# A delta-rule layer whose two recurrences of 16 chunks become one recurrence of 32 alternating slots

**Trace summary.** The page is one execution under the profiler, slowest core; times in us unless marked ns, Lnnn a source line. Parts: engine busy times, 40 slices in busy tenths (PEclk is TensorE's granted clock), DMA queues, the critical chain, the costliest instruction groups (busy, mean ns, idle before and its releaser), DMA issues. The chain is left out here.

```text
span 4761.8 us, 65638 instructions
## 1 busy us (share of the span) xinstructions
PE 3996.9 (84%) x23616; PEld 2761.6 (58%) x23616; DVE 2528.1 (53%) x4450; ACT 1959.6 (41%) x3579; POOL 2029.1 (43%) x2036
## 2 busy tenths in 40 slices
PE   5599679679999971995899979978888888899995
PEld 2477277445767641993445545546666666655663
DVE  4352562235555558234777733268888888512223
ACT  3313422233333320222566632268888887312222
POOL 3433123332232320664233211159999999442223
PEclk9798889799999985997899989989999999999997
DMA  4551062211000042995545420011111111732224
GB/s 128 177 171 30 27 187 80 70 49 45 10 19 10 14 136 83 292 297 143 146 142 147 119 80 31 27 55 50 52 50 50 52 45 52 229 128 41 46 46 128
DMA packets 311829, 438.69 MB, mean 92 GB/s; under 512 B 69094, under 2 KB 225574, under 8 KB 307382
## 3 DMA queue, kind: packets, MB, share of 16 engines
q1 hardware_dynamic: 288870, 403.60, 27.8%
q0 software_dynamic: 22512, 30.36, 3.5%
q10 hardware_dynamic: 128, 0.52, 0.0%
HBM read 304.36 MB, written 130.03 MB: 91 GB/s over the span
## 5 line engine op out<-in xcount | busy, mean ns | idle before, releaser
L3565 POOL TENSOR_TENSOR mamba_hC<-mamba_h_t,mamba_cb 128x512 f32<-128x512 f32 x512 | 673.4, 1341 | 78.6 <-DVE mamba_h_t L3078 76.5
L3078 DVE TENSOR_TENSOR_SCAN mamba_h_t<-mamba_dA,mamba_pB 128x512 f32<-128x512 f32 x512 | 596.4, 1206 | 120.2 <-PE mamba_pB L3456 48.4
L3456 PE MATMUL mamba_pB<-ident,mamba_dBT 128*128 128x128 f32 x2048 | 327.0, 284 | 59.5 <-DVE mamba_h_t L3078 53.2
L3254 ACT ACTIVATE mamba_dA<-mamba_delta,mamba_a_neg 128x512 f32<-128x512 f32 x512 | 356.3, 712 | 18.9 <-DVE mamba_h_t L3078 18.0
L3456 PEld LDWEIGHTS mamba_pB<-ident,mamba_dBT 128*128 128x128 f32 x2048 | 238.4, 144 | 197.2 <-issue 106.5
L3465 PE MATMUL mamba_pY<-ident,mamba_hC 128*128 128x128 f32 x2048 | 317.9, 279 | 17.0 <-POOL mamba_hC L3565 15.3
L1911 POOL TENSOR_SCALAR mqa_prob<-mqa_prob,mqa_rinv 128x128 f32<-128x128 f32 (+3 forms) x256 | 136.2, 532 | 425.4 <-DVE mqa_rinv L1687 424.3
L3245 ACT ACTIVATE mamba_dBT<-mamba_eT,mamba_b_t 128x512 f32<-128x512 f32 x384 | 273.5, 713 | 0.1
L2350 DVE TENSOR_REDUCE mha_nmax<-mha_pM 128x1 f32<-128x384 f32 (+3 forms) x352 | 216.1, 635 | 106.2 <-PE mha_pM L2658 103.2
L3465 PEld LDWEIGHTS mamba_pY<-ident,mamba_hC 128*128 128x128 f32 x2048 | 245.2, 144 | 26.4 <-POOL mamba_hC L3565 25.7
L1501 POOL DMA_INDIRECT top_sum<-top_y,top_xg x71 | 110.3, 1554 | 350.2 <-ACT top_y L1290 339.8
(11 more groups left out here) (611 smaller groups left out, 9304.1 us busy)
## 6 DMA issues: line engine op xcount, KB each, us to landing
expert_w<-in_L_ffn_W SPq DMA_DIRECT2D x48, 1024.0 KB
delta_shared<-delta_w SPq DMA_DIRECT2D x64, 576.0 KB, 4.7
mamba_cb<-mamba_c SPq DMA_DIRECT2D x128, 256.0 KB, 3.2
mha_qkT<-mha_parts_d SPq DMA_DIRECT2D x96, 256.0 KB, 5.0
delta_w<-delta_wst SPq DMA_DIRECT2D x32, 576.0 KB, 2.8
expert_w<-in_L_ffn_W SPq DMA_DIRECT2D x48, 256.0 KB
top_w<-in_L_ffn_w SPq DMA_DIRECT2D x24, 512.0 KB
top_slots<-top_y SPq DMA_DIRECT2D x1, 9159.0 KB, 35.4
```

What stands on the lines that cost most here:

```text
L3078: nc.vector.tensor_tensor_scan(h_t[:, n % RH, :], dA[:, n % RA, :], pB[n % 2][:, :], 0.0, ALU.mult, ALU.add).then_inc(z["scan_ready"], 1)
L3254: nc.scalar.activation(dA[:, n % RA, :], delta[:, a % 2, ct, :], ACT.Exp, scale=a_neg[:, ct, s:s + 1])\
L3456: last = nc.tensor.transpose(pB[n % 2][:, tok(t)], dBT[:, r % RS, t, ct * P:(ct + 1) * P], c.ident[:, :])
L3565: nc.gpsimd.tensor_tensor(hC[:, n % RO, :], h_t[:, n % RH, :], cb[:, r % RC, :], ALU.mult)\
```

**Old kernel.**

| what | value |
| --- | --- |
| time, median of 3 runs | 4765.06 us (4754.83 to 4769.2) |
| span of the profiled execution | 4761.8 us |
| PE / DVE / ACT / POOL busy, whole span | 84% / 53% / 41% / 43% |
| mean granted clock of PE, whole span | 0.925 |
| delta layer, first half's x loaded to last output (about) | 0 to 930 us |

**Reference program.**

```python
def _delta_rule_chunkwise(q, k, v, beta):
    ...
    A = jnp.where(tri_strict, -(kbc @ jnp.swapaxes(kc, -1, -2)), 0.0)
    M = eye - A
    T = solve_triangular(M, jnp.broadcast_to(eye, M.shape), lower=True)
    u = T @ vc
    w = T @ kbc

    def step(S, inp):
        q_i, k_i, u_i, w_i = inp
        attn = jnp.where(causal, q_i @ jnp.swapaxes(k_i, -1, -2), 0.0)
        u_adj = u_i - w_i @ S
        o_i = q_i @ S + attn @ u_adj
        return (S + jnp.swapaxes(k_i, -1, -2) @ u_adj, o_i)
    _, o = jax.lax.scan(step, S0, (mv(qc), mv(kc), mv(u), mv(w)))
```

**Change tried.** Both halves' first phases run one after the other. Then one recurrence of 32 slots runs; slot s is chunk s // 2 of half s % 2, with a state and a state bank of its own for each half. Since the tiles of the second half overwrite those of the first, the first half's q, k and v, and the keys of both halves, are stored to DRAM and read back by chunk. In a slot the product with the state uses k itself; DVE scales it and subtracts it from v (`residue`), and one inverse multiplies the result (`inverse_times`), so that inverse times keys is no longer computed. The keys of the state update are laid into zeroed tiles, one for each sequence, so that each matmul takes 128 rows in place of 32. The identity matmuls inside the slots are gone; 10 and then 16 stay ahead of slot 0. The output pipeline works on pairs of chunks of one half.

```diff
-        uw, attn, attnT, og, otok, xtok, yn, sqo, oT = (
...
+        S_of, oT, sqo, yn0, res, otok, xtok, yn1, attnT, og, attn = (
...
+        kz = kr[:, :, :].rearrange("p (n b) d -> p n b d", b=HB)
+        a_d, k_d = dram("a", [NCH, P, 3 * D]), dram("k", [HF, NCH, P, D])
+        NS, PAIR = HF * NCH, HF * NCH // 2
...
+                def load_early(ch):
+                    if ch >= 3:
+                        sp.wait_ge(z["ua_ready"], HF * (ch - 3) + 1)
+                    sp.dma_start(early[:, ch % 3, :], a_d[ch]).then_inc(early_in[ch % 3], 16)
...
+                def load_keys(s):
+                    ch, hf = divmod(s, HF)
+                    if s >= 4:
+                        sp.wait_ge(z["ks_ps"], s - 3)
+                    for bb in range(HB):
+                        sp.dma_start(kz[lanes(bb), s % 4, bb, :], k_d[hf, ch, lanes(bb), :]).then_inc(kz_in[s % 4], 16)
...
-                        if hf and bb == 0:
-                            for i in range(2):
-                                sp.wait_ge(y_st[i], 64 * 4 * hf)
...
+                        if hf == 0 and g % 8 == 4:
+                            keep(g // 8)
+                        if hf and g in (4, 8):
+                            sp.wait_ge(z["kr_ready"], NCH // 2 * HF)
+                            keep_keys(hf, g // 4 - 1)
...
+                def residue(s):
+                    ch, hf = divmod(s, HF)
+                    if hf == 0:
+                        dve.wait_ge(early_in[ch % 3], 16 * (ch // 3 + 1))
+                    dve.wait_ge(z["kq_ps"], s + 1)
+                    link(nc.vector.tensor_tensor(by_head(res[:, s % 2, :]), by_head(bank[0][:, 0:D]),
+                                                 rqk_of[:, hf, 1, ch, :].unsqueeze(2).to_broadcast([P, H, DH]), ALU.mult))
+                    nc.vector.tensor_tensor(res[:, s % 2, :], v_of(s), res[:, s % 2, :], ALU.subtract).then_inc(z["res_ready"], 1)
+
+                def adjusted(s):
+                    dve.wait_ge(z["ua_ps"], s + 1)
+                    if s >= 2:
+                        dve.wait_ge(z["out_ps"], s - 1)
+                    nc.vector.tensor_copy(ua[:, s % 2, :], bank[5][:, 0:D]).then_inc(z["ua_ready"], 1)
...
+                def inverse_times(s):
...
+                    pe.wait_ge(z["res_ready"], s + 1)
+                    for h in range(H):
+                        last = nc.tensor.matmul(bank[5][:, cols(h)], te[hf][:, i % 2, H * (ch % 4) + h, :],
+                                                res[:, s % 2, cols(h)], start=True, stop=True)
+                    last.then_inc(z["ua_ps"], 1)
...
+                def update(s):
+                    ch, hf = divmod(s, HF)
+                    pe.wait_ge(kz_in[s % 4], 64 * (s // 4 + 1))
+                    for bb in range(HB):
+                        for h in range(H):
+                            into = (bb * KD + h // 2) * DH
+                            last = nc.tensor.matmul(bank[7 if hf else 1][half(h), into:into + DH], kz[:, s % 4, bb, cols(h)],
+                                                    ua[:, s % 2, cols(h)], start=(ch == 0 and bb == 0 and h < 2),
+                                                    stop=(ch == NCH - 2), skip_group_check=True)
+                    last.then_inc(z["ks_ps"], 1)
...
+                for _ in range(10):
+                    full_array()
+                for s in range(2):
+                    scores(s, 0)
+                    for _ in range(4):
                         full_array()
...
+                    scores(s, 1)
+                    for _ in range(4):
                         full_array()
...
+                pe.wait_ge(z["s_zero"], 1)
+                for s in range(NS + 8):
+                    if s < NS:
+                        state_times(s)
+                    if s + 2 < NS:
+                        scores(s + 2, 0)
+                    if s < NS:
+                        inverse_times(s)
+                    if s + 2 < NS:
+                        scores(s + 2, 1)
+                    if 1 <= s <= NS:
+                        output(s - 1)
+                    for p in pair_at(s, 3):
+                        out_project(p)
+                    if s < NS:
+                        pe.wait_ge(z["ua_ready"], s + 1)
+                    if s < HF * (NCH - 1):
+                        update(s)
+                    for p in pair_at(s, 2):
+                        out_turn(p)
```

More of the change, by code:

```diff
@@ L4151, in chunk, with k_of, q_of, v_of @@
             return t[part, k, ch, :]
+        def k_of(s, part=slice(0, P)):
+            ch, hf = divmod(s, HF)
+            return [k_t[part, k, ch, :] if hf else early[part, ch % 3, D + k * P:D + (k + 1) * P] for k in range(KD)]
+        def q_of(s, part=slice(0, P)):
+            ch, hf = divmod(s, HF)
+            return [q_t[part, k, ch, :] if hf else early[part, ch % 3, k * P:(k + 1) * P] for k in range(KD)]
+        def v_of(s):
+            ch, hf = divmod(s, HF)
+            return vr[:, ch, :] if hf else early[:, ch % 3, 2 * D:3 * D]
+        def pair_at(s, after):
+            p, odd = divmod(s - 4 - after, 2)
+            return [p] if not odd and 0 <= p < PAIR else []
         def half(h):
@@ new lines, in load_rows, with store_tokens @@
+                def load_rows(hf, i):
+                    if i:
+                        sp.wait_ge(z["y_out"], HF * (2 * i - 1) + hf + 1)
+                    for bb in range(HB):
+                        sp.dma_start(xtok[lanes(bb), hf, :, :], rows_of(src, hf, bb, 4 * i, 4)).then_inc(xr_in[hf], 16)
+                def store_tokens(p):
+                    m, hf = divmod(p, HF)
+                    sp.wait_ge(z["y_out"], p + 1)
+                    for bb in range(HB):
+                        sp.dma_start(rows_of(dst, hf, bb, 2 * m, 2), yn[p % 2][lanes(bb), :, :]).then_inc(y_st[p % 2], 16)
@@ L4340, in _ @@
                         sp.dma_start(wr[:, n % 3, :], w_d[g]).then_inc(w_ld[n % 3], 16)
+                        if hf == 0 and g % 8 == 4:
[3 more added lines that the diff above has]
+                            keep_keys(hf, g // 4 - 1)
+                        if hf and g in (12, 14, 16):
+                            load_early(g // 2 - 6)
+                    if hf:
+                        sp.wait_ge(z["kz_clear"], 1)
+                        for s in range(4):
+                            load_keys(s)
                     sp.wait_ge(z["t_ready"], hf + 1)
@@ L4343, in _ @@
                         .then_inc(z["t_st"], 16)
+                    if hf == 0:
+                        load_x(HB)
+                        load_x(HB + 1)
                     sp.wait_ge(z["t_st"], 16 * (hf + 1))
[L4346 to L4374, removed]
+                    sp.wait_ge(z["te_clear"], hf + 1)
+                    load_inverses(hf, 0)
@@ L4375, in _ @@
+                    load_inverses(hf, 1)
                     sp.wait_ge(z["o_part"], FQ * (hf + 1))
                     sp.dma_start(runs_of(o_d, hf), vn[:, :, :]).then_inc(z["o_st"], 16)
[L4377 to L4385, removed]
+                    if hf == 0:
+                        for part in range(2):
+                            some = slice(part * NCH // 2, (part + 1) * NCH // 2)
+                            sp.dma_start(a_d.rearrange("n p x -> p n x")[:, some, 2 * D:], vr[:, some, :]).then_inc(z["v_kept"], 16)
+                        for part in range(2):
+                            keep_keys(hf, part)
@@ new lines, in _ @@
+                for hf in range(HF):
+                    load_rows(hf, 0)
+                sp.wait_ge(z["o_st"], 16 * HF)
+                for hf in range(HF):
+                    load_filtered(hf, 0)
+                for s in range(NS + 8):
+                    ch, hf = divmod(s, HF)
+                    for p in pair_at(s, 4):
+                        store_tokens(p)
+                        if p // HF % 2 and p // HF // 2 < NCH // 4 - 1:
+                            load_rows(p % HF, p // HF // 2 + 1)
+                    for p in pair_at(s, 1):
+                        if p // HF % 2 and p // HF // 2 < NCH // 4 - 1:
+                            load_filtered(p % HF, p // HF // 2 + 1)
+                    if hf == 0 and ch + 3 < NCH:
+                        load_early(ch + 3)
+                    if ch % 4 == 3 and ch // 4 + 2 < NCH // 4:
+                        load_inverses(hf, ch // 4 + 2)
+                    if s + 4 < HF * (NCH - 1):
+                        load_keys(s + 4)
@@ L4543, in out_stats @@
[L4543 to L4553, removed]
@@ new lines, in state, with squares @@
+                def state(s):
+                    hf = s % HF
+                    dve.wait_ge(z["ks_ps"], s + 1)
+                    nc.vector.tensor_copy(S[hf][0:DH, :, :, 0:DH].rearrange("p b k d -> p (b k) d"),
+                                          bank[7 if hf else 1][0:DH, :].rearrange("p (b d) -> p b d", d=DH))\
+                        .then_inc(z["s_dve"], 1)
+                def squares(p):
```

(143 more changed lines are left out.)

440 lines of the change are left out of this document (142 added, 298 removed).

**Predicted.** PE's order was taken to set the time: recurrences and tails fall from about 400 to 310 us, saving about 90; less 15 to 20 for stores and 15 for the clock, about 57 us, giving 4708 us, range 4650 to 4790.

**Effect.** New time over old: 0.974, so faster.

The changed kernel took 4641.41 us (median of 4 runs, 4633.32 to 4651.87), beside 4767.13 us (4754.83 to 4794.93) for the kernel before: a ratio of 0.974 with a 95% interval of 0.970 to 0.978, about 126 us less. The profiled execution has a span of 4640.9 us, before 4761.8 us.

A forecast was written before the change was run, and what follows sets the result against it.

The forecast's parts named there:

- One head and tail less: Ends of the recurrence: the change removes one head and one tail, leaving 16 us of head and 28 us of tail.
- the two recurrences with their ends: Kernel before: both recurrences and tails cost about 400 us, the second estimated at 195 us with its tail.
- The slot: New recurrence: a slot takes about 8.3 us, 32 of them 266 us; a chunk before took 8.1 us.
- The 1.3 us for the output pipeline: In each slot: estimated share of the output pipeline, 1.3 us, added to what is left of a chunk.
- The 0.5 us for the 128-row keys: In each slot: the 128-row key matmuls were estimated to add 0.5 us.
- The 0.9 us for the new series of state product, residue and inverse: In each slot: state product, two DVE operations and inverse in series were estimated to add 0.9 us.
- What was left of a chunk, 5.6 us: Chunk at full clock, 8.1 us, less 1.6 us of identity matmuls and 0.9 us of inverse times keys.
- The clock's 15 us: In the slots: 15 us allowed, in the likeliest case, for a lowered clock that nothing there holds up.
- the way to the other side: Slots: clock at half for most, 12.5 us a slot, kernel at about 4835 us; chance of slower 0.12.
- The copies of the state hidden in the other half's slot: In the slots: state copies, formerly waited for in each chunk, can hide in another half's slot; no separate size.
- The stores beside the first phases, 15 to 20 us: First phases: stores of q, k, v and keys share their DMA; waits behind them guessed to cost 15 to 20 us.

**Why the prediction was wrong.**

The direction was right and the size was not: a gain of 57 us was forecast, 126 us were measured, and the time lies below the range.

- **Main cause of the outcome.** PE was and is the limit in the recurrence, and it got less to do: its busy time there fell by 113 us (338 to 226 us). By the traces the steps from chunk to chunk take 74 us less, the heads, tails and the wait for the second half's x 69 us less, and the first phases 13 us more. The largest piece of PE's work that went is the identity matmuls (89.6 to 8.1 us), and the clock stayed up without them. That rests on the key matmuls over all 128 rows. With these put back to 32 rows and waits between the sequences, and all else of the change kept, the kernel took 4750.73 us, which takes back 109 of the 126 us. With the waits but 128 rows it took 4662.25 us. The two runs differ in the rows alone, by 88 us: the granted clock between 580 and 620 us was 0.50 in the one and 1.00 in the other. The other 21 us are the waits.
- **The 109 us are not a share of the gain.** That run had neither full rows nor identity matmuls. One with 32 rows and identity matmuls was not made. As an estimate, a group of 32-row key matmuls with its identity matmul took 0.70 us in the kernel before, so an update of four takes 2.8 us in place of 1.09; over 30 slots that is some 51 us more than the changed kernel, if the clock then stays up.
- **One head and tail less: right, with the tail undersized.** The prediction took the two recurrences with their ends for 400 us (405 measured) and gave the new one 16 us of head and 28 us of tail. Head and tail measured 11.5 and 43.0 us, from the end of the phase to the first adjusted values and from the last ones to the next layer's first statistics. Between the two first phases stands a wait of 6.7 us for the second half's x, which the sum did not have.
- **The slot: mis-sized, and this is the step that failed.** The prediction put a slot at 8.3 us; it took 6.49 us. Three terms were added to what was left of a chunk. The 1.3 us for the output pipeline were right (1.87 + 0.58 us in two slots, 1.2 a slot). The 0.5 us for the 128-row keys had the wrong sign: the update takes 1.09 us, where the four groups of the kernel before took about 0.38 us each, 1.5 in all. The 0.9 us for the new series of state product, residue and inverse are about 0.1 us, since the scores of the slot two ahead fill the time of the residue. These two terms are 1.7 us a slot, 54 us over 32 slots, most of the 69 us that were missed.
- **What was left of a chunk, 5.6 us: right by luck.** The identity matmuls and inverse times keys were taken off by the mean length of their records, 1.6 and 0.9 us, but these overlap their neighbours: from start to start in that chunk they took 1.1 and 0.7 us. The chunk also held a transposition of the output pipeline, 0.56 us, which the pipeline's term counted again. The two slips nearly cancel: without identity matmuls, inverse times keys and transposition that chunk took 5.7 us.
- **The clock's 15 us: not lost.** The prediction reserved them because nothing was left in the slots to hold the clock up, and named a clock at half for most slots, 4835 us, as the way to the other side (its own terms give about 4827 us). That fear fits the old form: the kernel before with only its identity matmuls left out took 4827.14 us, 64 us more than with them, at a granted clock of 0.50 for long stretches; that the two figures agree is chance, as it is another kernel. What the prediction did not see is that the wider key matmuls, which it booked as a cost, take the place of the identity matmuls. The identity matmuls put back into the changed kernel cost 42 us, 0.35 us each.
- **The copies of the state hidden in the other half's slot: right, and small.** The prediction took them for a wait in each chunk of the kernel before; its trace has PE wait 3.0 us for them in all, in 14 of 30 chunks. In the new form the alternation does hide a wait: with the slots in order, the second half's first and a larger ring for the loads, the kernel took 4652.45 us, and PE waited 15.0 us for the state copy, in 28 places of at most 0.8 us, where the changed kernel's matmuls show no such wait. By the medians the alternation is worth 11 us, by the trace 15 us; the intervals of the runs do not part 11 us from none.
- **The stores beside the first phases, 15 to 20 us: nearly right, as far as single traces tell.** The first phases lost 13 us, and the filters of both halves waited 12.5 us longer for their weights. But the same first phase of the first half took 306.4 and 298.4 us in two traces without the stores, so that 8 us of this can be scatter.

With the key matmuls put back to 32 rows, PE was busy 19.6 us of 20 between 580 and 620 us, at a granted clock of 0.50. The Trainium skill, "TensorE: Matmul & The Clock Gate", section "What's actually happening", says that a monitor sets PE's clock by how busy PE has been recently. By that rule alone, with the profile's busy time put in, that run should have kept the full clock, so here the measurement decides. In a run with the slots in order, whose first load came late, the clock was 0.50 for 40 us after PE had stood 7.2 us for that load. The Trainium skill, "TensorE: Matmul & The Clock Gate", section "HAM oscillation — how this bites in real kernels", warns of idle gaps of PE, and that run agrees in kind.

What stays open: why the full rows hold the clock is not shown, only that they do with the rest equal. A form of 32 rows without the waits was not tried, so it isn't known whether waits and rows could be parted at 32 rows too; nor was one of 32 rows with the identity matmuls, so how much of the gain would have come without the full rows is only estimated.

**What to carry to other kernels.**

Before booking a wider or zero-padded matmul as a cost, look at what the narrow form makes PE do besides: here 32 rows came with a wait between groups (0.8 us a slot) and a supply of useless matmuls to keep the clock. Ask of each dummy matmul whether real work can take its place in the same loop; leaving the dummies out without that made the kernel 64 us slower. When a slot is summed from parts, check each new series of steps for work that stands behind it in program order and fills it, and take a part off by the step from its start to the next start, not by the length of its record.

**What the runs showed of the hardware.**

- PE was busy for 20.00 us of 20 in the kernel before without its identity matmuls, and was granted 0.50 (1.2 GHz); in the changed kernel it was busy for 19.85 us of 20 and was granted 1.00 (2.4 GHz). From 565 to 570 us it was busy 4.86 of 5 us both with key matmuls over 32 rows and over 128, at 0.50 and at 1.00. A full row of busy digits does not tell the clock.
- A key matmul's record lasted 217 ns over 32 rows and 222 ns over 128 rows (medians of the kernel before and of the changed one): four times the rows cost next to nothing. The Trainium skill, "TensorE: Matmul & The Clock Gate", section "Why this matters for your kernels", says that a single matmul over 32 rows takes the time of one over 128, and this trace agrees.
- Once low, the clock came back late: with the slots in order, after PE had stood 7.2 us for a load at their start, the same matmuls that later ran at 1.00 were granted 0.50 from 580 to 620 us and 0.71 from 620 to 660 us.
